# Cross attention and a quantised FFN on eight cores: the last down projection in two parts, the cuts of the maxima in dense bf16, and a new order

## The chip, the cores and the metric

One Trainium2 chip, all eight cores. Each core does the whole computation for its own 8 of 64 batches; no core talks to another. The metric is the device time in microseconds of the slowest core.

## The reference

For each batch, `x` (64 channels by 256 positions) gets a cross attention with a context of the same shape, and then an FFN. Both add to `x`.

```python
x = x + xattn(layernorm(x), ctx)      # 8 heads, rope, softmax over 256 keys
x = x + ffn(layernorm(x))             # T=256 -> 1024 -> 256

def ffn(x, w_gate, w_up, w_down):
    gate, up = mx_linear(x, w_gate), mx_linear(x, w_up)
    return mx_linear(silu(gate) * up, w_down)
# mx_linear rounds both factors in blocks of 32 that share a power of two:
# scale = 2**(floor(log2(max|block|)) - 2); q = clip(round(x/scale ...)) * scale
```

## The kernel before

**Stages.** A core's 8 batches are 4 pairs; a pair fills 128 partitions. For each pair: layer norm; projections of q and k (`project_qk`, two halves), rotation (`rope`), a cut of q and k into three bf16 parts (`high`, `rest`, `middle`, `low`), and a move of the parts by DMA into stacks, so that a bf16 matmul of 96 rows gives products as exact as float32. Pair 0's parts go straight into the stacks (`first_tiles`, tiles of two heads: SyncE loads tiles 0 and 2, ScalarE's queue 1 and 3), later pairs' over DRAM (`parts_out`, `stacks`).

Per batch and head, `scores` fill a PSUM bank, VectorE takes the maximum over the keys (`max`, L888), GpSimd cuts the 16 negated maxima of a batch into three bf16 parts (`cut_max`, four steps, L1180 and L1184), TensorE turns them (`turn_max`), ScalarE copies them out and SyncE puts them into the stack as three more rows (`load_max`). The scores are then computed once more, transposed and with the maximum taken off (`scores_t`, L582), ScalarE takes the exponential (`exp`, L740), and TensorE multiplies with v (`pv`, L594), in 16 groups of heads. There are 64 of each of `scores`, `max`, `scores_t` and `exp` on a core; number n belongs to batch n // 8.

After a pair's last `pv`: turn, divide by the sums, turn back, `project_out`, `residual`, the second layer norm (`ln2_stats`, `ln2_moments`, `ln2_scales`, `ln2_rstd`, `normalise_x2`), the rounding of x (`x_amax`, `x_power`, `x_inverse`, `x_scaled`, `x_round`, `x_quantise`), `turn_xq`. The FFN then goes in two halves of 512 inner channels; half m = 2*pair + n: `gate_up` for gate (bank M0) and for up (bank M1), `gate` (tanh on ScalarE, L817), `silu` and `inner` on VectorE, `inter_amax`, `inter_power`, `inter_inverse`, `inner_scale` (L428), `inter_round`, `inner_quantise` (L434), `turn_iq` into bank M2 and `evacuate_iq` (ScalarE). With both halves there, `down` (eight matmuls, L688, into M2), `finish` (L990) and the store. GpSimd scales and quantises the halves 0 to 5, VectorE (`VECTOR_INNER`) 6 and 7.

Beside it, the three weight matrices are quantised in six chunks of 512 KB (`w_amax`, `w_power`, `w_inverse`, `w_scaled`, `w_anchor`, `w_round`, `w_add` at L405, `w_subtract` at L1217, `w_quant` at L1222) and turned (`turn_weights`). `load_weights` entry i loads chunk i + 1.

**Order.** All is fixed by a table of steps. Every engine runs through steps 0 to 297 and does in each what is due, in the fixed order of its own loop; a step number orders the operations of one engine, and across engines only semaphores count:

```python
for step in range(STEPS):
    for n in due(step, "scores_t"):
        scores_t(n)
    for n in due(step, "scores"):
        scores(n)
```

**Banks.** PSUM has eight banks: two for `scores` (0, 1), two for `scores_t` (2, 3), one for `pv`, and M0, M1, M2 (5 to 7) for all else. `take(bank, frees=...)` makes TensorE wait until the bank's last tenant has been read: M0 is free for the next gate half when `silu` has read it, M2 after `evacuate_iq` or `finish`.

**The scales of a layer norm.** `ln1_scales` (L880, L881) and `ln2_scales` (L925, L926) on VectorE write minus the mean and the variance plus epsilon; GpSimd raises the latter to the power -1/2 (L1124, L1134) and normalises (L1129, L1139). A `cut_max` writes its bf16 parts into the upper halves of float32 words of `nm`, which have been cleared.

Of the kernel before, what the change touches and what calls it, by code (L numbers as in the profile page):

```python
# [51 lines left out]
NM = ("maximum", "rest", "high", "middle", "low")  # L52

# [19 lines left out]
    "load_weights": (3, 8, 29, 30, 48),  # L73
    "load_inputs": (4, 5, 6, 7),
    "parts_out": (40, 65, 107),
    "stacks": (23, 31, 50, 54, 82, 96, 126, 148),
    "load_max": (47, 64, 92, 118, 136, 159, 191, 206),
    "store": (254, 283, 294, 297),
# [30 lines left out]
    "evacuate_qk": (8, 9, 22, 24, 33, 34, 64, 70),
    "first_tiles": (25, 38),  # L110
    "high": (14, 31, 51, 81),
    "middle": (19, 35, 58, 97),
    "evacuate_v": (10, 13, 127, 167),
    "evacuate_max": (47, 63, 91, 113, 135, 158, 189, 205),
    "evacuate_o": (92, 110, 143, 159, 184, 208, 229, 244),
    "evacuate_back": (132, 181, 226, 255),
    "evacuate_xq": (194, 222, 256, 273),
    "gate": (197, 204, 227, 233, 258, 263, 275, 284),
    "evacuate_iq": (235, 243, 266, 270, 285, 286, 294, 296),
# [1211 lines left out]
```

## Time and profile before

| | |
|---|---|
| median of 3 runs | 136.79 us (136.65 to 137.01) |
| profiled execution, own time | 137.09 us |
| its span, slowest core (core 1) | 135.3 us |
| spans of the eight cores | 132.3 to 135.3 us |
| TensorE busy / VectorE / ScalarE / GpSimd | 104.1 / 109.8 / 81.3 / 94.5 us |

The rows further down are of core 1. Times count from the start of its span. In the chain of waits every piece released the next one. In a timeline, neighbours of one line are merged (x2), and a bracket gives the idle time before it and what ended it. A TensorE time is modelled from its pipelined matmuls.

### The profile page before, as it was taken

How to read it: one execution, taken by the hardware profiler on the slowest of the kernel's cores; microseconds unless marked ns; L12 is line 12 of the kernel's file. 1: busy time of each engine (PE TensorE's matmuls, PEld its weight loads, DVE VectorE, ACT ScalarE, POOL GpSimd, SP SyncE). 2: the span in 40 equal slices, each digit the busy share in tenths (PEclk: the TensorE clock that was granted, in tenths of full speed). 3: DMA queues.
4: the chain of work that ended last, by engine and by line, in shares of the span. 5: the costliest groups of instructions: out<-in, count | busy, mean ns of one | idle time of the engine just before them, and what ended most of it. 6: DMA issues, size and time to landing. Idle time of an engine off the chain costs nothing.

```text
span 135.3 us, 2282 instructions; the slowest of 8 cores (132.3 to 135.3 us)
## 1 busy us (share of the span) xinstructions
PE 104.1 (77%) x704; PEld 54.2 (40%) x704; DVE 109.8 (81%) x227; ACT 81.3 (60%) x154; POOL 94.5 (70%) x111
## 2 busy tenths in 40 slices
PE   0088679423689998999989999899999949495652
PEld 0066546111156334346533575443444523152330
DVE  5706997949897899699999898988969967999921
ACT  4023460940086889989979978889799621514120
POOL 7510379886999989999989885999777795155000
PEclk9999999955555999999999999999999995868655
DMA  4799404779474191348330400000000010001001
GB/s 107 154 322 255 140 7 85 185 220 208 97 246 127 27 202 43 95 126 171 62 113 0 116 8 0 0 8 4 0 2 7 0 39 0 0 0 39 12 32 39
DMA packets 13075, 11.16 MB, mean 82 GB/s; under 512 B 1531, under 2 KB 11387, under 8 KB 13063
## 3 DMA queue, kind: packets, MB, share of 16 engines
q1 hardware_dynamic: 12023, 10.61, 30.1%
q10 hardware_dynamic: 1040, 0.40, 1.5%
q8 instruction: 6, 0.10, 0.3%
q14 instruction: 6, 0.05, 0.1%
HBM read 7.21 MB, written 2.88 MB: 75 GB/s over the span
## 4 chain that ended last, share of the span: by engine, by line
PE 43%; DVE 24%; POOL 9%; issue 8%; ACT 7%; DMA 5%; ACTq 3%; DVEq 0%; POOLq 0%
DVE nm L888 10%; PE ps L610 8%; PE ps L594 8%; PE ps L568 7%; PE ps L582 6%; PE ps L670 5%; DMA k_stack<-parts_sb 5%; PE ps L688 3%; DVE q_stack L1049 3%; ACTq L457 2%; ACT probs L740 2%; ACT iq_t L776 2%; DVE w_am L1025 2%; PE ps L639 2%; POOL y L411 2%
## 5 line engine op out<-in xcount | busy, mean ns | idle before, releaser
L888 DVE TENSOR_REDUCE nm<-ps 128x2 f32<-128x512 f32 x64 | 40.9, 683 | 7.0 <-PE ps L568 6.7
L740 ACT ACTIVATE probs<-ps 128x512 f32<-128x512 f32 x64 | 36.1, 598 | 4.4 <-PE ps L582 2.9
L568 PE MATMUL ps<-k_stack,q_stack 96*128 96x256 bf16 x128 | 25.7, 299 | 7.6 <-DMA k_stack<-parts_sb 4.2
L582 PE MATMUL ps<-q_stack,k_stack 99*128 99x512 bf16 x64 | 22.8, 399 | 0.8 <-ACT probs L740 0.7
L568 PEld LDWEIGHTS ps<-k_stack,q_stack 96*128 96x128 bf16 x128 | 10.0, 103 | 22.4 <-DVE nm L888 7.9
L594 PE MATMUL ps<-probs,v_sb 128*32 128x256 f32 x256 | 18.0, 386 | 0.0
L610 PE MATMUL ps<-xn,w_attn_sb 128*128 128x256 f32 x16 | 8.9, 662 | 9.2 <-POOL xn L1129 9.2
L1217 POOL TENSOR_TENSOR w_r<-w_raw,w_anchor 128x1024 bf16<-128x1024 f32 x6 | 12.8, 2125 | 0.0
L1222 POOL TENSOR_TENSOR w_q<-w_r,w_pow 128x1024 bf16<-128x1024 bf16 x6 | 11.4, 1912 | 0.5 <-DVE w_r L1046 0.5
L1208 POOL TENSOR_TENSOR w_raw<-w_raw,w_inv 128x1024 f32<-128x1024 f32 x6 | 11.6, 1941 | 0.0
L803 ACT CAST parts_sb<-qk 128x768 bf16<-128x768 f32 (+1 forms) x8 | 5.8, 775 | 8.2 <-POOL qk L1159 6.9
L1124 POOL TENSOR_TENSOR rstd<-var,minus_half 128x1 f32<-128x1 f32 x4 | 2.6, 646 | 10.5 <-DVE var L881 10.5
L428 POOL TENSOR_TENSOR y<-inter,inv 128x512 f32<-128x512 f32 x6 | 6.4, 1060 | 4.6 <-DVE inv L976 4.5
L582 PEld LDWEIGHTS ps<-q_stack,k_stack 99*128 99x128 bf16 x64 | 6.1, 100 | 8.4 <-ACT probs L740 5.6
L610 PEld LDWEIGHTS ps<-xn,w_attn_sb 128*128 128x128 f32 x16 | 4.9, 327 | 11.4 <-issue 7.8
L817 ACT ACTIVATE tanh_sb<-ps 128x512 f32<-128x512 f32 x8 | 4.8, 598 | 7.2 <-PE ps L670 7.2
L594 PEld LDWEIGHTS ps<-probs,v_sb 128*32 128x32 f32 x256 | 6.3, 108 | 6.9 <-issue 3.7
L1180 POOL CAST nm<-nm 128x16 bf16<-128x16 f32 x16 | 6.9, 434 | 2.8 <-DVE nm L888 2.1
L610 PE MATMUL ps<-c_in,w_attn_sb 128*128 128x256 f32 x16 | 8.5, 633 | 0.0
L776 ACT COPY iq_t<-ps 128x512 bf16<-128x512 bf16 x8 | 4.7, 585 | 6.2 <-PE ps L679 6.1
L434 POOL TENSOR_TENSOR iq<-r,pow 128x512 bf16<-128x512 fp8e4 x6 | 6.4, 1074 | 2.2 <-DVE r L983 2.2
L688 PE MATMUL ps<-down_t,iq_t 128*128 128x256 bf16 x32 | 6.3, 361 | 1.7 <-ACT iq_t L776 1.5
(98 smaller groups left out, 215.8 us busy)
## 6 DMA issues: line engine op xcount, KB each, us to landing
parts_scratch<-parts_sb SPq DMA_DIRECT2D x12, 192.0 KB, 3.6
q_stack<-parts_scratch SPq DMA_DIRECT2D x12, 96.0 KB
k_stack<-parts_scratch SPq DMA_DIRECT2D x6, 192.0 KB
w_raw<-in_w_gate SPq DMA_DIRECT2D x2, 512.0 KB, 6.9
w_raw<-in_w_up SPq DMA_DIRECT2D x2, 512.0 KB, 6.7
w_raw<-in_w_down SPq DMA_DIRECT2D x2, 512.0 KB, 6.0
x_in<-in_x SPq DMA_DIRECT2D x4, 128.0 KB, 6.2
c_in<-in_ctx SPq DMA_DIRECT2D x4, 128.0 KB, 5.9
```

Source lines behind the costliest of these rows:

```text
L568: mm = nc.tensor.matmul(ps[:, S_BANK + hh, qt * T:(qt + 1) * T], q_stack[0:STACK_ROWS, slot, hh, tile, qt * P:(qt + 1) * P], k_stack[0:STA ...
L582: nc.tensor.matmul(ps[:, T_BANK + kt, :], k_stack[0:SHIFT_ROWS, slot, tile, kt * P:(kt + 1) * P], q_stack[0:SHIFT_ROWS, slot, :, tile, :], ...
L594: mm = nc.tensor.matmul(ps[32 * j:32 * j + 32, O_BANK, g * T:(g + 1) * T], v_sb[:, p % 2, kt, 8 * b + 4 * g + j, :], probs[:, quad % 2, j ...
L610: nc.tensor.matmul(ps[:, M0 + i // 2, (i % 2) * T:(i % 2 + 1) * T], w_qk[:, i, :], src, start=True, stop=True).then_inc(s_qkp, 1)
L688: mm = nc.tensor.matmul(m2_half, iq_t[:, i // 4, (i % 4) * P:(i % 4 + 1) * P], down_t[:, i, :], start=(i == 0), stop=(i == 7))
L740: nc.scalar.activation(probs[:, (n // 4) % 2, (n // 2) % 2, n % 2, :], ps[:, T_BANK + n % 2, :], ACT.Exp, scale=HD ** -0.5).then_inc(s_exp, 1)
L776: nc.scalar.copy(iq_t[:, n, :], m2_bf[:, 0:HALF]).then_inc(s_iqe, 1)
L888: nc.vector.tensor_reduce(nm[:, b, NM.index("maximum"), at:at + NQ], ps[:, S_BANK + n % 2, :].rearrange("p (q k) -> p q k", q=NQ), AX.X, A ...
L1180: return nc.gpsimd.tensor_copy(nm_as_bf16(b, to), nm[:, b, NM.index(name), :])
L1208: nc.gpsimd.tensor_tensor(blocks(chunk(w_raw, c)), blocks(chunk(w_raw, c)), spread(chunk(w_inv, c, SCALES), SCALES), ALU.mult).then_inc(s_ ...
L1217: nc.gpsimd.tensor_tensor(w_r[:, c % 2, :], chunk(w_raw, c), w_anchor[:, c % 2, :], ALU.subtract).then_inc(s_wr, 1)
L1222: nc.gpsimd.tensor_tensor(blocks(chunk(w_q, c)), blocks(w_r[:, c % 2, :]), spread(chunk(w_pow, c, SCALES), SCALES), ALU.mult).then_inc(s_w ...
```

## The change

- The last pair's `down` becomes two parts (`down_last`): four matmuls after each half's `evacuate_iq`, into the bank of `scores` 0. The last half's gate and up go to the banks of `scores_t`, and its turned values to the second bank of `scores`.
- `VECTOR_INNER` is (7,) and not (6, 7): GpSimd scales and quantises half 6.
- The bf16 parts of the maxima get a dense tile of their own, `nm_parts`; the clearing of `nm` goes.
- VectorE's `ln1_scales` and `ln2_scales` go. GpSimd adds epsilon (`ln1_var`, `ln2_var`) and subtracts the mean itself.
- The table of steps is new for every stage (300 steps).

```diff
+def inner_bank(p, n, m):
+    return T_BANK + m if (p, n) == (LAST, 1) else M0 + m
+def iq_turned(p, n):
+    return ps[:, S_BANK + 1, :].bitcast(BF16) if (p, n) == (LAST, 1) else m2_bf
+def down_out(p):
+    return ps[:, S_BANK, 0:T] if p == LAST else m2_half
...
-                take(M0 + m, frees=(s_int if m else s_hg, 2 * p + n + 1))
+                if (p, n) == (LAST, 1):
+                    pe.wait_ge(s_exp, 8 * BATCHES)
+                else:
+                    take(M0 + m, frees=(s_int if m else s_hg, 2 * p + n + 1))
...
             def turn_iq(p, n):
                 wait_inner(pe, s_iq, s_iq_v, 2 * p + n)
-                take(M2, frees=(s_iqe, 2 * p + n + 1))
+                if (p, n) == (LAST, 1):
+                    pe.wait_ge(s_max, 8 * BATCHES)
+                else:
+                    take(M2, frees=(s_iqe, 2 * p + n + 1))
...
+            def down_last(n):
+                pe.wait_ge(s_iqe, 2 * LAST + n + 1)
+                if n == 0:
+                    pe.wait_ge(s_max, 8 * BATCHES)
+                for i in range(4 * n, 4 * n + 4):
+                    mm = nc.tensor.matmul(down_out(LAST), iq_t[:, n, (i % 4) * P:(i % 4 + 1) * P], down_t[:, i, :],
+                                          start=(i == 0), stop=(i == 7), skip_group_check=True)
+                if n == 1:
+                    mm.then_inc(s_dn, 1)
...
-                nc.vector.tensor_scalar(minus_mean2[:, :], mv2[:, 0:1], -1.0, None, ALU.mult)
-                nc.vector.tensor_scalar(var2[:, :], mv2[:, 1:2], EPS, None, ALU.add).then_inc(s_var2, 1)
+            def ln2_var(p):
+                pool.wait_ge(s_mv2, p + 1)
+                nc.gpsimd.tensor_scalar(var2[:, :], mv2[:, 1:2], EPS, None, ALU.add).then_inc(s_var2, 1)
...
-                nc.gpsimd.tensor_scalar(xn2[:, :], x2[:, p, :], minus_mean2[:, :], rstd2[:, :],
-                                        ALU.add, ALU.mult).then_inc(s_xn2, 1)
+                nc.gpsimd.tensor_scalar(xn2[:, :], x2[:, p, :], mv2[:, 0:1], rstd2[:, :],
+                                        ALU.subtract, ALU.mult).then_inc(s_xn2, 1)
...
+        nm_rest = sb("nm_rest", [P, 2, NQ * HEADS])
+        nm_parts = sb("nm_parts", [P, 2, PARTS, NQ * HEADS], BF16)
...
+                high, middle, low = (nm_parts[:, b, r, :] for r in range(PARTS))
-                    nm_round(b, "maximum", "high").then_inc(s_nmh, 1)
+                    nc.gpsimd.tensor_copy(high, maximum).then_inc(s_nmh, 1)
...
-VECTOR_INNER = (2 * PAIRS - 2, 2 * PAIRS - 1)
+VECTOR_INNER = (2 * PAIRS - 1,)
```

Of the new table, the orders that matter below (an arrow reads "then"):

```text
SyncE queue    before: ..., chunk 1, x 2, ctx 2, x 3, ctx 3, chunk 2, first tiles 0, chunk 3, chunk 4, first tiles 1, parts_out 1, load_max 0, chunk 5, stacks 2, 3, load_max 1, parts_out 2
               after:  ..., x 2, ctx 2, x 3, ctx 3, chunk 1, chunk 2, chunk 3, first tiles 0, chunk 4, first tiles 1, parts_out 1, load_max 0, stacks 2, 3, chunk 5, parts_out 2, load_max 1
VectorE start  before: w_amax 0, first_rotation 2, 3, w_power 0, ln1_stats 2, ln1_moments 2, first_rotation 4, 5, 6, ln1_stats 3, w_amax 1, ..., w_amax 2, max 0..5, w_power 2, max 6, 7, w_round 0, w_amax 3, w_add 0, max 8..15, w_amax 4, w_round 1, 2, w_inverse 2, w_add 1, w_power 3, max 16
               after:  w_amax 0, ln1_stats 2, ln1_moments 2, ln1_stats 3, first_rotation 2, ln1_moments 3, first_rotation 3, 4, 5, 6, w_power 0, w_inverse 0, w_amax 1, 2, 3, max 0, 1, w_power 1, max 2, w_power 2, w_inverse 1, max 3..5, w_round 0, max 6, 7, w_add 0, max 8..12, w_amax 4, max 13, 14, w_inverse 2, w_round 1, 2, w_power 3, max 15, w_power 4, w_inverse 3, 4, w_add 1, max 16
GpSimd start   before: rest 1, w_scaled 1, low 1, ln1_rstd 3, cut_max 0, normalise_x 3, cut_max 1, 2, 3, rope of pair 2, w_subtract 0, cut_max 4
               after:  rest 1, rope of pair 2 (first), low 1, rope (rest), cut_max 0, 1, 2, 3, w_scaled 1, w_subtract 0, rest 2, low 2, cut_max 4..7, rope of pair 3, w_scaled 2, w_subtract 1, cut_max 8
               later, after: ..., x_scaled 0, w_quant 4, x_quantise 0, ln2 and normalise_x2 of pair 1, cut_max 28
TensorE        before: scores 15, scores_t 0, 1, project_qk 6, scores_t 2, 3, project_qk 7, scores 16
               after:  scores 14, project_qk 6, scores_t 0, 1, scores 15, project_qk 7, scores_t 2, 3, turn_max 1, scores 16
               later, after: scores 59, ..., pv 20, 21, turn_xq 0, scores 63, scores_t 48, 49, gate_up 0
ScalarE start  before: high 0, middle 0, evacuate_qk 2, 3, first tiles 0; later exp 0, 1, middle 2, exp 2
               after:  high 0, evacuate_qk 2, middle 0, evacuate_qk 3, first tiles 0; later w_anchor 1, middle 2, exp 0, 1, evacuate_qk 6, 7, exp 2
TensorE end    before: gate_up 12, 13 (half 6), down 1, gate_up 14, 15 (half 7), turn_iq 4, 5, down 2, turn_iq 6, 7, down 3
               after:  gate_up 12, 13, 14, down 1, gate_up 15, turn_iq 4, 5, down 2, turn_iq 6, 7, down_last 0, 1
VectorE end    before: inter_amax 6, finish 1, inter_power 6, inter_round 5, inter_inverse 6, silu 7, inner_scale 6, inner 7, inter_round 6, inter_amax 7, inter_power 7, inner_quantise 6, inter_inverse 7, finish 2, inner_scale 7, inter_round 7, inner_quantise 7, finish 3
               after:  inter_amax 6, inter_round 5, silu 7, finish 1, inter_power 6, inter_inverse 6, inner 7, inter_amax 7, inter_power 7, inter_inverse 7, inner_scale 7, inter_round 6, inter_round 7, finish 2, inner_quantise 7, finish 3
```

## Rows read from the trace of the kernel before

**Rows 1.** Page, parts 1 and 2: busy shares, and GB/s in 40 slices of 3.38 us

```profile
PE 104.1 (77%) x704; PEld 54.2 (40%) x704; DVE 109.8 (81%) x227; ACT 81.3 (60%) x154; POOL 94.5 (70%) x111
...
GB/s 107 154 322 255 140 7 85 185 220 208 97 246 127 27 202 43 95 126 171 62 113 0 116 8 0 0 8 4 0 2 7 0 39 0 0 0 39 12 32 39
```

**Rows 2.** Windows: stretch, length, busy us of each engine, clock, DMA share, GB/s

```profile
28.00:44.00 16.00, 10.78 (x34) 5.39 (x35) 12.60 (x20) 5.86 (x10) 13.82 (x18) 0.50 0.65 171
44.00:100.00 56.00, 53.57 (x473) 25.92 (x470) 50.68 (x102) 49.59 (x96) 49.15 (x54) 1.00 0.25 59
...
123.00:136.00 13.00, 5.20 (x33) 2.86 (x31) 6.54 (x15) 2.61 (x5) 1.04 (x1) 0.61 0.09 32
```

**Rows 3.** Chain of waits, 22 to 45 us: start, us, what

```profile
22.89 6.65 DMA k_stack<-parts_sb
...
31.86 1.13 DVE w_am L1025
32.99 1.13 DVE w_raw L405
```

**Rows 4.** Timeline, 0 to 30 us, DMA issues of the SyncE queue

```profile
9.61 0.43 SPq L477 DMA_DIRECT2D w_raw<-in_w_up  x1
...
18.22 1.48 SPq L457 DMA_DIRECT2D q_stack<-parts_sb  x2
...
22.58 0.57 SPq L477 DMA_DIRECT2D w_raw<-in_w_up  x1
```

**Rows 5.** Timeline, 30 to 45 us: start, us, engine, line, operation

```profile
30.24 1.29 DVE L888 TENSOR_REDUCE nm<-ps 128x2 f32<-128x512 f32 x2 [1.97 <-PE ps L568]
...
32.70 0.20 POOL L1180 CAST nm<-nm 128x16 bf16<-128x16 f32 x1
...
32.98 1.22 POOL L1184 TENSOR_TENSOR nm<-nm 128x16 bf16<-128x16 f32 x1
...
40.15 1.07 ACT L740 ACTIVATE probs<-ps 128x512 f32<-128x512 f32 x2
```

**Rows 6.** Groups by line and form: busy us, mean ns of one, idle before

```profile
L1180 POOL CAST nm<-nm 128x16 bf16<-128x16 f32 x16 | 6.9, 434 | 2.8 <-DVE nm L888 2.1
...
L1134 POOL TENSOR_TENSOR rstd<-var,minus_half 128x1 f32<-128x1 f32 x4 | 2.3, 576 | 1.4 <-DVE var L926 1.3
...
L872 DVE BATCH_NORM_STATS2 bn<-x_in 128x6 f32<-128x256 f32 x4 | 1.6, 407 | 0.0
...
L926 DVE TENSOR_SCALAR var<-mv 128x1 f32<-128x1 f32 x4 | 0.6, 145 | 0.0
```

**Rows 7.** Groups of the page, GpSimd's weight steps

```profile
L1217 POOL TENSOR_TENSOR w_r<-w_raw,w_anchor 128x1024 bf16<-128x1024 f32 x6 | 12.8, 2125 | 0.0
L1222 POOL TENSOR_TENSOR w_q<-w_r,w_pow 128x1024 bf16<-128x1024 bf16 x6 | 11.4, 1912 | 0.5 <-DVE w_r L1046 0.5
```

**Rows 8.** Timeline, 118 to 136 us

```profile
119.86 1.92 PE L688 MATMUL ps<-down_t,iq_t 128*128 128x256 bf16 x8
...
121.69 0.69 DVE L964 TENSOR_REDUCE am<-inter 128x16 f32<-128x512 f32 x1
...
122.67 0.60 ACT L817 ACTIVATE tanh_sb<-ps 128x512 f32<-128x512 f32 x1 [2.94 <-PE ps L670]
...
123.20 1.04 POOL L434 TENSOR_TENSOR iq<-r,pow 128x512 bf16<-128x512 fp8e4 x1 [0.73 <-DVE r L983]
...
123.90 0.89 DVE L428 TENSOR_TENSOR y<-inter,inv 128x512 f32<-128x512 f32 x1
...
125.46 1.45 PE L688 MATMUL ps<-down_t,iq_t 128*128 128x256 bf16 x8 [0.77 <-ACT iq_t L776]
...
127.45 0.68 DVE L428 TENSOR_TENSOR y<-inter,inv 128x512 f32<-128x512 f32 x1
...
129.38 0.61 PE L679 MATMUL ps<-ident,iq 128*128 128x128 bf16 x4 [1.11 <-DVE iq L434]
...
130.75 1.86 PE L688 MATMUL ps<-down_t,iq_t 128*128 128x256 bf16 x8 [0.77 <-ACT iq_t L776]
```

More of the change, by code:

```diff
@@ L50 @@
 SLOTS = 4
-NM = ("maximum", "rest", "high", "middle", "low")
 BLOCK = 32
@@ L72 @@
 AT = {
[L73 to L78, printed above, removed]
+    "load_weights": (7, 8, 9, 28, 56),
+    "load_inputs": (3, 4, 5, 6),
+    "parts_out": (36, 59, 107),
+    "stacks": (24, 29, 48, 51, 78, 99, 126, 149),
+    "load_max": (47, 68, 95, 116, 145, 161, 187, 209),
+    "store": (256, 286, 296, 299),
@@ L104 @@
     "exp": (
[3 rows of a table removed]
-    ),
[L109 to L119, printed above, removed]
@@ L120 @@
-    "evacuate_weights": (107, 121, 175, 186, 239, 245),
[3 rows of a table added]
+    ),
+    "evacuate_qk": (9, 10, 22, 24, 30, 31, 58, 62),
+    "first_tiles": (25, 36),
+    "high": (19, 28, 48, 79),
+    "middle": (23, 32, 52, 100),
+    "evacuate_v": (11, 13, 133, 169),
+    "evacuate_max": (47, 66, 94, 113, 144, 160, 186, 208),
+    "evacuate_o": (93, 115, 146, 154, 191, 206, 232, 246),
+    "evacuate_back": (140, 177, 228, 256),
+    "evacuate_xq": (200, 217, 257, 275),
+    "gate": (204, 211, 229, 238, 260, 265, 277, 281),
@@ L147 @@
-    "inter_round": (225, 238, 247, 255, 275, 283, 288, 295),
-    "inner_quantise": (227, 239, 255, 256, 279, 284, 291, 296),
-    "finish": (254, 281, 293, 297),
-    "w_add": (42, 60, 122, 143, 179, 195),
-    "w_round": (40, 56, 58, 87, 114, 141, 142, 160, 169, 193, 194, 223),
-    "w_anchor": (36, 54, 112, 139, 150, 155),
-    "normalise_x": (3, 14, 24, 42),
-    "rest": (33, 56, 89),
-    "low": (38, 61, 103),
-    "normalise_x2": (171, 207, 243, 262),
-    "w_scaled": (30, 35, 80, 111, 116, 136),
@@ L158 @@
-    "w_subtract": (51, 63, 129, 147, 187, 199),
-    "w_quant": (93, 98, 154, 162, 208, 229),
-    "w_amax": (13, 24, 29, 41, 54, 77),
-    "w_power": (16, 26, 37, 61, 85, 86),
-    "w_inverse": (27, 28, 59, 109, 110, 111),
-    "x_power": (177, 212, 246, 264),
-    "x_inverse": (178, 214, 248, 265),
-    "inter_power": (217, 219, 239, 249, 268, 276, 282, 290),
-    "inter_inverse": (220, 221, 240, 251, 271, 277, 284, 292),
-    "first_rotation": (8, 9, 14, 15, 19, 20, 22),
-    "rope": (25, 27, 29, 46, 48, 49, 69, 72, 76),
@@ new lines @@
+    "ln2_moments": (169, 195, 236, 261),
+    "ln2_var": (170, 197, 242, 262),
+    "x_amax": (176, 202, 244, 265),
+    "x_scaled": (185, 209, 250, 270),
+    "x_round": (194, 211, 253, 271),
+    "x_quantise": (196, 212, 255, 272),
+    "silu": (207, 212, 230, 240, 262, 273, 280, 284),
+    "inner": (210, 213, 237, 246, 263, 275, 281, 288),
+    "inter_amax": (214, 218, 241, 250, 266, 276, 282, 289),
+    "inner_scale": (223, 227, 256, 257, 275, 279, 288, 292),
+    "inter_round": (227, 238, 257, 258, 279, 283, 293, 294),
@@ new lines @@
+    "inner_quantise": (231, 240, 258, 265, 281, 284, 294, 296),
+    "finish": (256, 285, 295, 299),
+    "w_add": (41, 61, 108, 151, 173, 203),
+    "w_round": (38, 54, 55, 86, 106, 142, 144, 162, 163, 185, 186, 225),
+    "w_anchor": (34, 50, 97, 128, 151, 163),
+    "normalise_x": (3, 15, 23, 24),
+    "rest": (30, 51, 89),
+    "low": (35, 56, 103),
+    "normalise_x2": (172, 201, 244, 264),
+    "w_scaled": (28, 45, 73, 120, 128, 135),
+    "w_subtract": (48, 78, 113, 154, 177, 213),
+    "w_quant": (92, 97, 145, 163, 187, 234),
@@ new lines @@
+    "w_amax": (13, 26, 27, 28, 50, 87),
+    "w_power": (24, 31, 33, 56, 58, 118),
+    "w_inverse": (25, 34, 53, 59, 60, 134),
+    "x_power": (182, 206, 248, 267),
+    "x_inverse": (184, 209, 249, 269),
+    "inter_power": (219, 220, 245, 252, 268, 277, 286, 290),
+    "inter_inverse": (221, 222, 247, 254, 274, 278, 287, 291),
+    "first_rotation": (9, 10, 18, 20, 21, 22, 23),
+    "rope": (25, 26, 27, 32, 36, 38, 64, 67, 69),
+    "ln1_rstd": (2, 14, 21, 22),
+    "ln2_rstd": (171, 198, 243, 263),
@@ L728, in _ @@
                 for p in due(step, "down"):
-                    down(p)
+                    if p < LAST:
+                        down(p)
+                    else:
+                        down_last(p - LAST)
                 for i in due(step, "turn_weights"):
@@ L1058, in _ @@
                     ln1_moments(p)
-                for p in due(step, "ln1_scales"):
-                    ln1_scales(p)
                 for p in due(step, "invert"):
@@ L1070, in _ @@
                     ln2_moments(p)
-                for p in due(step, "ln2_scales"):
-                    ln2_scales(p)
                 for p in due(step, "x_amax"):
```

127 lines of the change are left out of this document (55 added, 72 removed), and 24 rows, old and new, of the table AT.

## The prediction

> **What bounds the kernel now.** I read the page's busy shares first: no engine is full, VectorE with 81% is the busiest [rows 1]. So I cut the span into stretches. Between 44 and 100 us all four engines are busy 88 to 96% of the time [rows 2]: TensorE, VectorE, ScalarE and GpSimd hand work to each other in an order that is written out by hand, and no one of them can be called the bound. The two ends are different, and there the change can be priced.
>
> In the first stretch the chain of waits shows a transfer of 6.65 us, from 22.89 to 29.54, then two maxima, then 1.13 us of a weight's block maxima (L1025) and 1.13 us of a weight addition (L405) on VectorE, and only then the first maximum of the second batch, at 34.12 [rows 3]. The transfer brings the last tile of the first batch's stacks. The SyncE queue issued two 512 KB weight chunks back to back from 22.58, about when the tile's own pieces went out [rows 4], and the DMA moved 220 and 208 GB/s in the slices from 27.1 to 33.8 [rows 1]. So the first exponentials start at 40.15 [rows 5], late in a span of 135.
>
> In the last stretch one half of one pair runs alone from engine to engine: turn (129.38, 0.61), copy out of the bank, eight matmuls of the down projection (130.75, 1.86) and the final addition [rows 8]. The mean clock there is 0.61, mostly the lower level, 1.2 GHz [rows 2], and nothing hides any of it.
>
> **The change part by part: the start.** (1) The weight chunks. Chunk 3, issued at 22.58 now, goes out behind chunk 2, which left at 9.61 [rows 4]; chunk 1 gives way to the inputs of pairs 2 and 3. One of the two chunks ahead of the last tile is gone: 512 KB at 220 GB/s is 2.4 us, if all of it stood in front; nothing, if the tile's own small pieces set its time. I take 1.6, nearer the full figure, because the DMA moves data all through that time, and only 7 GB/s in the slice from 16.9 to 20.3 [rows 1], where chunk 3 now fits.
> (2) Against it: two statistics (0.42 us each) and one aggregation of later pairs now stand before `first_rotation 2` [rows 6], and ScalarE copies half of the second pair's projection before `middle 0`. VectorE loses what stood between the later steps, so the tile loads, issued from 18.22 [rows 4], go out some 0.7 us later on SyncE and 0.3 on ScalarE. Scores 0 slip by 0.7. Maxima 0 to 5 slip with them, but VectorE waited 1.97 us for the last tile [rows 5], and that covers it; only the 0.3 counts. Net of (1) and (2): 1.3 us sooner, between 2.1 sooner and 0.7 later.
> (3) `w_amax 3` moves from behind maximum 7 to ahead of maximum 0, into time in which VectorE waits for tiles: 1.13 of the path [rows 3], call it 1.2 with its issue. Its data come with (1); were they late, the whole 1.2 would come back.
> (4) `w_power 4`, `w_inverse 3` and `w_inverse 4` are pulled ahead of maximum 16: an estimate of 0.2 each from how short the 128x1 ones are [rows 6], 0.6 later.
> (5) The cuts of the maxima. GpSimd finishes pair 1's `low` and pair 2's rotation before `cut_max 0`, so `normalise_x 3` no longer splits the first cuts. Then TensorE does one projection while it would wait for a maximum. ScalarE has `middle 2` and the last projection's copies ahead of exponentials 0 and 2; GpSimd must have cut the rest by then, which I get at about 37.4, and exponential 0 at 38.7 against 40.2. This agrees with the sum of the VectorE steps.
> Start: -1.3 - 1.2 + 0.6 = -1.9; I take -1.8. At scores 16 all four engines have the same work behind them before and after, so the lead is clean there. Range 2.5 sooner to 0.5 later.
>
> **Dense bf16 parts.** A cast of 128x16 has a mean of 434 ns [rows 6], but one without a neighbour takes 0.20, as at 32.70; the long ones are like the 1.22 us of L1184 at 32.98 [rows 5], beside VectorE's L405, which ran to 34.12 [rows 3]. It is the neighbour that makes them long, not the stride of the output. Dense writes leave that neighbour in place: I take 0, with at most 0.1 us on each of 24 writes to gain, covered by GpSimd's other work, and nothing to lose. The transposed read and the clearing that goes are worth nothing either: neither is on the chain.
>
> **Scales on GpSimd.** Eight times two VectorE operations of 0.15 leave [rows 6], some 0.2 a pair. GpSimd gains eight additions of 128x1, a form that the trace lacks on GpSimd. Bounds: nothing, and its power of the same shape, 0.58 [rows 6]. I take 0.2, as a short cast. With one more hand-over in its place, that is 0.1 more than now on pair 3's chain, which I leave out of the sum, 0.4 in the worst case and 0.2 less in the best. Behind the wait for moments GpSimd holds only the same pair's power and normalisation.
>
> **The middle (44 to 106 us).** The order is new and the work the same. With all engines near full [rows 2] neither a gain nor a loss follows from the sums of their work. I take 0, and bounds of 1.5 sooner and 2.0 later: what a single GpSimd weight step costs when it gets in the way, 2.1 or 1.9 [rows 7].
>
> **The tail.** (a) Gate and up of the last half get banks of their own. Now the last gate matmuls follow `down 1` (119.86, 1.92), since their bank is freed late, and the last tanh starts at 122.67 [rows 8]; with the gate ahead of `down 1` the tanh comes 2 us sooner, at 120.7. VectorE, busy with the block maxima of half 6 to 122.4 [rows 8], is what is late next, so this gives only 0.1 by itself. The new waits, for all exponentials and all maxima, were met 20 us before.
> (b) Half 6's scaling and quantising leave VectorE: 0.89 for the scaling, 0.7 for the other [rows 8]. GpSimd does such a step in 1.04; it is idle from 124.24 on [rows 2, 8]. Of the 1.6, 0.3 comes back: `finish 2` stands ahead of the last quantise and `down 2` (125.46, 1.45) can't end much sooner. The last quantise would end 1.3 sooner, at 128.0.
> (c) But VectorE's scaling took 0.89 us at 123.90, when GpSimd's quantise ran from 123.20 to 124.24, and 0.68 alone at 127.45 [rows 8]: an operation with two inputs in SBUF is held while GpSimd works. GpSimd's quantise 6 needs `inter_round 6`, which now stands behind VectorE's last scaling; I get it at 127.05 to 128.1, over the last quantise. That then ends at 128.8, so only 0.5 of the 1.3 is left. The Trainium skill says why (SBUF — State Buffer, "Who interferes with whom"): a VectorE instruction with two SBUF inputs and a GpSimd instruction that reads SBUF exclude each other for a whole instruction, whichever began first; by that rule the tail gives 1.4, without it 1.8, and the case's rows agree with the rule.
> (d) The first four of the last eight matmuls run while the last copy is made: half of 1.86, 0.93 off the path. Turn and copy stay.
> Tail: -0.5 - 0.9 = -1.4; between -2.1 and -0.5.
>
> **Sum.** Against the profiled execution's own time, 137.09: 137.09 - 1.8 - 1.4 = 133.9. That execution is 0.3 above the median of the runs, 136.79; the same 3.2 off the median gives 133.6, my forecast.
>
> **Rivals.** *Only the tail pays* (20%): the middle hands the start's lead back, as a transfer or a cut comes no sooner. For it: TensorE is busy 96% between 44 and 100 [rows 2]. Against it: all engines, GpSimd too, are ahead at scores 16. Time 136.79 - 1.4 = 135.4.
> *Both, and the clock* (10%): TensorE had 0.50 of its clock, 1.2 GHz, from 28 to 44 us, after waits for tiles, and 0.61 at the end [rows 2]; with its work denser there the full clock comes back sooner. Up to another 1.5: 132.1.
> *No effect* (6%): the start gives nothing because the tile's own pieces set its landing, the tail gives 0.5, the middle takes it back: 136.8.
> *Slower* (14%): GpSimd's weight steps now stand before links that TensorE waits for in order. `w_subtract 1` (2.1) is ahead of `cut_max 8`, and `w_quant 4` (1.9) ahead of `x_quantise 0`, behind whose turn now stand scores 63 and the scores of batches 6 and 7 [rows 7]. If both are late by their full length, the middle loses 4.0, more than the 3.2: 137.6. It decides from a combined loss of 3.2 on. Against it: I find `x_quantise 0` done about 4.6 us after scores 59, and TensorE has some 4.5 us to do until then; and GpSimd is 2 us ahead when it comes to `w_subtract 1`.
>
> **How the numbers follow.** 50% for the forecast; the cases above take the rest. About 0.3% (0.4 us) is what a measurement can tell from no change. Faster by more: 50 + 20 + 10 = 80%; within: 6%; slower: 14%. The range goes from 131.8 (the start at 2.3, the tail at 1.8, most of the clock) to 136.4; above it lie no effect and slower, under 20% with the far end below. The forecast's own range is 132.3 to 135.0.
>
> **What would show it.** In the profile after: scores 8 by 32 us and maximum 8 by 32, not 34.1; exponential 0 before 39; GpSimd's casts still 0.20; the last gate's tanh before 121.5 on the old scale, and VectorE's last quantise held until GpSimd's ends; four down matmuls after the last copy, 0.9 us. I am wrong if the last tile lands no sooner than 29, or if the stretch from scores 16 to the last exponential is over 1 us longer than now.

## The result: 5% slower, and the profile after

| | before | after |
|---|---|---|
| median | 136.72 us (136.64 to 137.01, 4 runs) | 143.89 us (143.35 to 145.48, 4 runs) |
| ratio after / before | | 1.054, 95% interval 1.045 to 1.063 |
| span of the slowest core, its execution's own time | 135.3 (core 1), 137.09 | 141.9 (core 6), 144.29 |
| spans of the eight cores | 132.3 to 135.3 | 137.9 to 141.9 |

The forecast was 133.6, with a range of 131.8 to 136.4. The sign is wrong, and no rival came near: the slow one ended at 137.6. Medians are of all executions; ratios and intervals leave out those in which the cores of one die ran longer at a lower clock.

The page of the kernel after, parts 1 and 2, beside [rows 1]. GpSimd is busy for 8.9 us more (94.5 before). Eight small additions (2.1 us by their groups) and one half's scaling and quantising (2.2) are less than half of that:

```profile
PE 105.7 (75%) x701; PEld 53.2 (37%) x704; DVE 110.6 (78%) x209; ACT 81.2 (57%) x154; POOL 103.4 (73%) x120
...
GB/s 119 159 325 210 253 13 70 209 66 195 70 161 282 147 0 111 0 41 208 96 111 6 115 3 0 0 3 5 3 2 0 5 2 37 0 0 0 37 37 37
```

By stage, the slowest core of each: maximum 16 starts at 45.35 (44.34 before), the last exponential ends at 110.67 (104.00), the span ends at 141.9 (135.3). So 1.0 us is lost in the start, 5.7 between maximum 16 and the last exponential, and the tail is as long as it was.

Where it went, in the groups of after by line and form, core 6. The first two lines are the normalisations; the last two are a TensorE and a VectorE line that waited for them (9.2 us for TensorE and 0.2 for VectorE before):

```profile
L1166 POOL TENSOR_SCALAR xn<-x,mv,rstd 128x256 f32<-128x256 f32 x4 | 6.0, 1493 | 0.6 <-POOL rstd L1161 0.5
L1152 POOL TENSOR_SCALAR xn<-x_in,mv,rstd 128x256 f32<-128x256 f32 x4 | 5.4, 1359 | 0.5 <-PE ps L621 0.3
...
L1209 POOL CAST nm_parts<-nm 128x16 bf16<-128x16 f32 x8 | 2.7, 340 | 1.1 <-DVE nm L915 1.1
...
L1157 POOL TENSOR_SCALAR var<-mv 128x1 f32<-128x1 f32 x4 | 0.9, 229 | 0.7 <-DVE mv L948 0.7
...
L621 PE MATMUL ps<-xn,w_attn_sb 128*128 128x256 f32 x16 | 8.5, 634 | 10.6 <-POOL xn L1152 10.6
...
L952 DVE TENSOR_REDUCE am<-xn 128x8 f32<-128x256 f32 x4 | 1.7, 420 | 5.0 <-POOL xn L1166 5.0
```

The same two lines in the kernel before (the prediction had no row for them):

```profile
L1139 POOL TENSOR_SCALAR xn<-x,minus_mean,rstd 128x256 f32<-128x256 f32 x4 | 2.2, 555 | 0.6 <-POOL rstd L1134 0.5
L1129 POOL TENSOR_SCALAR xn<-x_in,minus_mean,rstd 128x256 f32<-128x256 f32 x4 | 2.2, 552 | 0.4 <-PE ps L610 0.2
```

One tile in, one out, two scalars per partition: the same work. Only the first operation is another, a subtraction where an addition was, and an instruction that took 0.55 us takes 1.23 when nothing is beside it and up to 2.3 when something is. Windows of the kernel after, beside [rows 2] (44 to 60 is new; the last line is core 1):

```profile
28.00:44.00 16.00, 11.02 (x36) 4.62 (x35) 15.01 (x26) 8.79 (x17) 14.05 (x15) 0.55 0.58 141
44.00:60.00 16.00, 14.16 (x75) 5.05 (x75) 11.29 (x17) 9.06 (x18) 13.63 (x15) 0.68 0.34 93
44.00:100.00 56.00, 51.68 (x415) 24.30 (x416) 46.79 (x83) 43.01 (x81) 45.70 (x54) 0.91 0.24 64
...
44.00:60.00 16.00, 14.26 (x124) 5.91 (x128) 14.00 (x23) 12.44 (x24) 15.03 (x17) 1.00 0.39 109
```

That is the second thing to see: TensorE, which had its full clock from 44 us on [rows 2], falls back towards 1.2 GHz between 44 and 60. The mean there is 1.00 on cores 1, 4 and 7, whose spans are 137.9 to 138.1, and 0.68 to 0.79 on the other five, at 139.7 to 141.9. The three cores with the full clock are still 2.6 us or more above every core of the kernel before, so the clock is not the whole of the loss.

Ahead of the fall TensorE waits for GpSimd's cut of the second batch: 1.42 us on core 6, whose clock then is 0.50 from 46 to 56 us. On core 1 the same wait is 1.53, and its clock stays at 1.00, so the wait alone does not decide it. Core 6, then core 1:

```profile
44.75 0.24 PE L639 MATMUL ps<-ident,nm_parts 128*48 128x128 bf16 x1 [1.42 <-POOL nm_parts L1218]
46.00:56.00 10.00, 9.88 (x51) 3.39 (x55) 6.57 (x11) 4.26 (x8) 8.86 (x11) 0.50 0.36 94
...
44.44 0.24 PE L639 MATMUL ps<-ident,nm_parts 128*48 128x128 bf16 x1 [1.53 <-POOL nm_parts L1218]
46.00:56.00 10.00, 9.11 (x77) 3.47 (x75) 9.24 (x15) 7.22 (x15) 9.64 (x10) 1.00 0.36 96
```

The third is where the chain of waits runs. Part 4 of the page, before and then after (the chain after is followed back to 31.8 us only), and four pieces of the chain after. GpSimd has 25% of the span in it, not 9%. Its weight steps (L1231, `w_subtract`) stand in it between links: the one at 88.32 splits the cut of a batch's maxima, whose turn (L639) TensorE can start only at 90.62:

```profile
PE 43%; DVE 24%; POOL 9%; issue 8%; ACT 7%; DMA 5%; ACTq 3%; DVEq 0%; POOLq 0%
...
PE 26%; POOL 25%; DVE 12%; issue 10%; ACT 3%; POOLq 1%; DVEq 0%
...
79.45 2.14 POOL w_r L1231
...
85.34 2.27 POOL xn L1166
...
88.32 2.08 POOL w_r L1231
90.62 0.24 PE ps L639
```

In the timeline, core 6: the first tiles are issued at 20.09, not 18.22 [rows 4]; the normalisations of pairs 1, 2 and 3 stand ahead of pair 2's rotation; and the one at 85.34 takes 2.27, beside a weight addition that started at 85.29. The last tile of the first batch lands at 29.54, as it did before [rows 3], and maximum 8 starts at 34.23 (34.1 before), since the weight addition ahead of it takes 2.30 beside GpSimd's work:

```profile
15.04 1.23 POOL L1152 TENSOR_SCALAR xn<-x_in,mv,rstd 128x256 f32<-128x256 f32 x1
...
18.15 1.74 POOL L1152 TENSOR_SCALAR xn<-x_in,mv,rstd 128x256 f32<-128x256 f32 x1
...
20.09 1.48 SPq L468 DMA_DIRECT2D q_stack<-parts_sb  x2
20.22 1.23 POOL L1152 TENSOR_SCALAR xn<-x_in,mv,rstd 128x256 f32<-128x256 f32 x1 [0.33 <-PE ps L621]
...
29.54 0.14 PEld L579 LDWEIGHTS ps<-k_stack,q_stack 96*128 96x128 bf16 x2 [0.53 <-DMA k_stack<-parts_sb]
...
32.00 2.30 DVE L416 TENSOR_TENSOR w_raw<-w_raw,w_anchor 128x1024 f32<-128x1024 f32 x1
34.23 1.27 DVE L915 TENSOR_REDUCE nm<-ps 128x2 f32<-128x512 f32 x2
...
85.29 1.22 DVE L416 TENSOR_TENSOR w_raw<-w_raw,w_anchor 128x1024 f32<-128x1024 f32 x1
85.34 2.27 POOL L1166 TENSOR_SCALAR xn<-x,mv,rstd 128x256 f32<-128x256 f32 x1
...
133.95 1.30 PE L717 MATMUL ps<-down_t,iq_t 128*128 128x256 bf16 x8 [0.77 <-ACT iq_t L808]
...
134.84 1.16 POOL L445 TENSOR_TENSOR iq<-r,pow 128x512 bf16<-128x512 fp8e4 x1 [1.78 <-DVE r L1006]
...
135.29 0.43 DVE L1013 SCALAR_TENSOR_TENSOR out_sb<-ps,x 128x256 f32<-128x256 f32 x1 [0.19 <-PE ps L717]
135.63 0.92 DVE L445 TENSOR_TENSOR iq<-r,pow 128x512 bf16<-128x512 fp8e4 x1
...
136.06 1.16 PE L697 MATMUL ps<-ident,iq 128*128 128x128 bf16 x8 [0.81 <-POOL iq L445]
136.70 1.13 ACT L808 COPY iq_t<-ps 128x512 bf16<-128x512 bf16 x2 [2.90 <-PE ps L697]
137.34 1.89 PE L706 MATMUL ps<-down_t,iq_t 128*128 128x256 bf16 x8
```

The last lines answer to [rows 8]: the turns of halves 6 and 7 come as one group of eight, so do the copies, and all eight matmuls of the last down projection (1.89) run after them, as before.

### The profile page after: what moved, and what is told of

It reads as the page before. It is cut to its first block, busy times and chain, and to the rows that moved or that the text cites. A ratio compares the mean times of both kernels' runs of the same rounds, so it can differ in the third digit from the quotient of the medians.

```text
span 141.9 us, 2269 instructions; the slowest of 8 cores (137.9 to 141.9 us)
## 1 busy us (share of the span) xinstructions
PE 105.7 (75%) x701; PEld 53.2 (37%) x704; DVE 110.6 (78%) x209; ACT 81.2 (57%) x154; POOL 103.4 (73%) x120
## 4 chain that ended last, share of the span: by engine, by line
PE 26%; POOL 25%; DVE 12%; issue 10%; ACT 3%; POOLq 1%; DVEq 0%
PE ps L579 7%; PE ps L605 6%; PE ps L593 5%; POOL w_r L1231 4%; DVE nm L915 4%; POOL xn L1166 3%; POOL iq L445 2%; PE ps L651 2%; POOL rstd L1161 2%; POOL nm_rest L1212 2%; POOL nm_parts L1218 1%; POOL nm_parts L1209 1%; PE ps L706 1%; POOL w_q L1236 1%; POOL w_raw L1222 1%
## 5 line engine op out<-in xcount | busy, mean ns | idle before, releaser
L915 DVE TENSOR_REDUCE nm<-ps 128x2 f32<-128x512 f32 x64 | 41.6, 682 | 8.5 <-PE ps L579 7.9
L579 PE MATMUL ps<-k_stack,q_stack 96*128 96x256 bf16 x128 | 28.2, 321 | 8.8 <-DVE nm L915 7.1
L593 PE MATMUL ps<-q_stack,k_stack 99*128 99x512 bf16 x64 | 23.8, 411 | 0.5 <-ACT probs L772 0.3
L605 PE MATMUL ps<-probs,v_sb 128*32 128x256 f32 x256 | 19.6, 412 | 0.1
L1231 POOL TENSOR_TENSOR w_r<-w_raw,w_anchor 128x1024 bf16<-128x1024 f32 x6 | 12.8, 2129 | 1.5 <-DVE w_raw L416 1.5
L439 POOL TENSOR_TENSOR y<-inter,inv 128x512 f32<-128x512 f32 x7 | 7.5, 1088 | 3.8 <-DVE inv L999 3.8
L445 POOL TENSOR_TENSOR iq<-r,pow 128x512 bf16<-128x512 fp8e4 x7 | 7.5, 1077 | 3.5 <-DVE r L1006 3.5
L416 DVE TENSOR_TENSOR w_raw<-w_raw,w_anchor 128x1024 f32<-128x1024 f32 x6 | 8.4, 1396 | 0.0
L818 ACT ACTIVATE qk_raw<-ps,tables_sb 128x256 f32<-128x256 f32 x8 | 3.3, 471 | 8.3 <-PE ps L621 8.3
L621 PE MATMUL ps<-c_in,w_attn_sb 128*128 128x256 f32 x16 | 7.7, 578 | 0.0
L1048 DVE TENSOR_REDUCE w_am<-w_raw 128x32 f32<-128x1024 f32 x6 | 7.1, 1204 | 0.0
```

What stands on the lines that cost most here:

```text
L416: ops.tensor_tensor(y, y, w_anchor[:, c % 2, :], ALU.add).then_inc(done, 1)
L439: ops.tensor_tensor(blocks(y2[:, n, :]), blocks(inter[:, n, :]), spread(inv2[:, n, :], 16), ALU.mult).then_inc(done, 1)
L445: ops.tensor_tensor(blocks(iq[:, n, :]), blocks(r2[:, n, :]), spread(pow2[:, n, :], 16), ALU.mult).then_inc(done, 1)
L579: mm = nc.tensor.matmul(ps[:, S_BANK + hh, qt * T:(qt + 1) * T], q_stack[0:STACK_ROWS, slot, hh, tile, qt * P:(qt + 1) * P], k_stack[0:STA ...
L593: nc.tensor.matmul(ps[:, T_BANK + kt, :], k_stack[0:SHIFT_ROWS, slot, tile, kt * P:(kt + 1) * P], q_stack[0:SHIFT_ROWS, slot, :, tile, :], ...
L605: mm = nc.tensor.matmul(ps[32 * j:32 * j + 32, O_BANK, g * T:(g + 1) * T], v_sb[:, p % 2, kt, 8 * b + 4 * g + j, :], probs[:, quad % 2, j ...
```

## The experiments

Each was timed in rounds against the kernel before, which stood at 136.6 to 136.9 (e16: one execution, for its rows).

| run | us | ratio (95%) |
|---|---|---|
| e1_add | 139.15 | 1.017 (1.014 to 1.021) |
| e2_vector_scales | 140.93 | 1.027 (1.019 to 1.034) |
| e3_subtract_before | 143.75 | 1.053 (1.050 to 1.057) |
| e4_dense_and_tail | 136.77 | 0.999 (0.997 to 1.002) |
| e5_order_before | 138.04 | 1.010 (1.006 to 1.013) |
| e6_start_after | 140.74 | 1.030 (1.026 to 1.033) |
| e7_start_before | 143.02 | 1.049 (1.044 to 1.054) |
| e8_mended_tail | 135.82 | 0.994 (0.991 to 0.996) |
| e9_tail_round | 135.55 | 0.993 (0.990 to 0.996) |
| e10_chunk3_early | 134.52 | 0.983 (0.981 to 0.985) |
| e11_chunk3_amax3 | 134.71 | 0.985 (0.982 to 0.988) |
| e12_ln2_subtract | 140.91 | 1.031 (1.029 to 1.034) |
| e13_start_sync_vector | 143.46 | 1.051 (1.047 to 1.055) |
| e14_start_rest | 141.82 | 1.038 (1.035 to 1.041) |
| e15_best | 134.44 | 0.984 (0.981 to 0.987) |
| e16_forms | 138.04 (one run) | |

**The form of the normalisation.** e1 is the changed kernel with the old operation; it normalises x plus the mean:

```diff
-    ... mv1[:, p, 0:1], rstd1[:, p, :], ALU.subtract, ALU.mult)
+    ... mv1[:, p, 0:1], rstd1[:, p, :], ALU.add, ALU.mult)
```

> Changed kernel with add in place of subtract in GpSimd's two normalisations, same operands (so x plus the mean is normalised, not x minus the mean). If the form (subtract, multiply) is what made them slow: 0.55 us again and not 1.23, GpSimd busy 5.5 us less. If it is the operand (the mean read out of the aggregate's pair): 1.23 stays. Theory A (the slow form makes most of the loss, in all pairs): 138.5, 5 us below the changed kernel. Theory B (the new order loses by itself, the form costs only its 0.7 at the start and 0.7 in pair 3's chain): 142.3.

e2 keeps the result: minus the mean and the epsilon come from VectorE again, in the changed order.

> Changed kernel with both scales of a layer norm back on VectorE and add and multiply on GpSimd, as before; the new order, dense parts and the tail stay. Theory A: as e1 or 0.3 to 1 us better, since a hand-over and 2 us of GpSimd go too: 137.5 to 138.2. Theory B: 142.

It was expected at 137.5 to 138.2 and came to 140.93, above e1. The two intervals overlap, and the profiled executions took 139.28 and 139.17, so whether the scales are better on VectorE in the new order stays open.

e3 is the kernel before with the subtract form in both norms, and nothing else but a wait that keeps the mean from being overwritten:

```diff
-    ... minus_mean2[:, :], rstd2[:, :], ALU.add, ALU.mult)
+    ... mv2[:, 0:1], rstd2[:, :], ALU.subtract, ALU.mult)
```

> Kernel before with only the normalisations changed to subtract and multiply, with the mean read from the aggregate (VectorE still writes its scales). Theory A: each 1.23 us, time 136.7 + 4 to 5 = 141. Theory B: only the places on the path: 136.7 + 1.4 to 2 = 138.5.

e12 has it in the second norm alone.

> The kernel before, with the subtract form in the second layer norm alone (four instructions; the same output). With both it cost 6.8 us for eight instructions that took 0.67 longer each. Theory 'each one stands in a chain that all engines follow': the start's share in that run was 2.8 (first exponential at 42.99, not 40.15) and belongs to the first norm, so the second alone costs the rest, 4.0: 140.8. Rival 'only the last pair's is on the path': 0.7 to 1.5, 138.

The normalisations of e1, and then of e3:

```profile
L1166 POOL TENSOR_SCALAR xn<-x,mv,rstd 128x256 f32<-128x256 f32 x4 | 3.3, 820 | 0.6 <-POOL rstd L1161 0.5
L1152 POOL TENSOR_SCALAR xn<-x_in,mv,rstd 128x256 f32<-128x256 f32 x4 | 2.7, 683 | 0.5 <-PE ps L621 0.3
...
L1140 POOL TENSOR_SCALAR xn<-x,mv,rstd 128x256 f32<-128x256 f32 x4 | 4.9, 1224 | 0.6 <-POOL rstd L1135 0.5
L1130 POOL TENSOR_SCALAR xn<-x_in,mv,rstd 128x256 f32<-128x256 f32 x4 | 4.9, 1222 | 0.4 <-POOL rstd L1125 0.2
```

With the same operands e1 is back at 0.56 for most of them; its means are higher because the new order puts one of each four beside VectorE's work (1.61 and 1.06). So it is not the mean read out of the aggregate. The form alone, in the old kernel, costs 5.3%, as much as the whole change; in the changed kernel, taking it away gives back 3.6% (1.054 to 1.017). Eight instructions, each 0.67 longer (5.4 us of GpSimd), cost 7 us: more than one for one. The second norm's four, 2.7 us of work, cost 4.2. The rival that only the last pair's is on the path falls.

e16 asks which operation is slow. Its groups on GpSimd:

> A run for the rows of GpSimd alone. In the mended kernel with chunk 3 early, the first layer norm multiplies by the deviation and then subtracts (multiply, subtract; not the norm), the second subtracts alone, with one scalar and no multiplication. In the runs before (subtract, multiply) took 1.23 us for 128x256 and (add, multiply) 0.55. If any subtraction with a scalar per partition is slow on GpSimd, both rows are at 1.2 or the second a little under it. If only the pair beginning with a subtraction is slow, both are near 0.55. If it goes by operations that aren't commutative in first place, the first is 0.55 and the second 1.2.

```profile
L1168 POOL TENSOR_SCALAR xn<-x_in,rstd,minus_mean 128x256 f32<-128x256 f32 x4 | 4.9, 1221 | 0.4 <-POOL rstd L1163 0.2
L1178 POOL TENSOR_SCALAR xn<-x,minus_mean 128x256 f32<-128x256 f32 x4 | 3.7, 929 | 0.6 <-POOL rstd L1173 0.5
```

(multiply, subtract) takes 1.22, like (subtract, multiply); a subtraction alone 0.93; only (add, multiply) 0.55. So every form seen with a subtraction by a scalar per partition is slow, wherever it stands, even alone. An addition alone, a multiplication alone or two multiplications were not run, so it stays open whether the subtraction is what is slow or (add, multiply) is what is quick.

**The tail and the dense parts**, with the order of before ahead of them, and the scales on VectorE:

> Kernel before with the dense parts and the last pair's tail (own banks, down in two parts, half 6 on GpSimd, its order), the order before that and the scales as before. By the prediction's tail: 136.7 - 1.4 = 135.3, dense 0. Rival: VectorE's last quantise is held by GpSimd's and the second turn waits for the first, so less than 0.5 is left: 136.3 or more.

Nothing came of it. In its trace the last tanh starts at 120.49, 2.2 sooner (1.8 counted from the last exponential), as forecast; but `down 2` starts at 126.15 and takes 1.86, `finish 2` (128.06) stands ahead of the last quantise (128.40; before 128.63), and the turn of half 6 waits for `finish 2`, since both use bank M2. e8 mends that:

```diff
 def down_out(p):
+    if p == LAST - 1:
+        return ps[:, O_BANK, 0:T]
     return ps[:, S_BANK, 0:T] if p == LAST else m2_half
...
-    "finish": (254, 285, 295, 297)
+    "finish": (254, 285, 296, 297)
```

> The kernel before with the dense parts and the tail of the change, and that tail mended: the down projection of pair 2 goes to the bank of pv, which is free, so the turn of half 6 has no bank to wait for, and the final addition of pair 2 stands behind the last quantise on VectorE. In the run without the mending this addition stood at 128.06, 0.4 us, ahead of the last quantise, and the turns of halves 6 and 7 came together at 128.63. Theory: the turn of half 6 and its copy run under half 7's rounding, so the first half of the last down projection is hidden (0.9 us) and the last quantise comes 0.35 sooner: 136.77 - 1.2 = 135.6. Rival: TensorE runs at 1.2 GHz in the tail and the two last halves end together anyway, 0.3 at most: 136.5.

0.6%, some 0.85 us. Its last quantise starts sooner but is held until GpSimd's of half 6 has ended: 1.42 us, not 0.68. e9 moves one rounding as well (`inter_round` 6 from step 294 to 289):

> The mended tail with one more move on VectorE: the rounding of half 6 (0.4 us) goes from behind the scaling of half 7 to behind the block maxima of half 7. In the run before GpSimd had scaled half 6 by 124.21 and then waited 1.75 us for that rounding, so its quantise ended at 127.12 and both turns came together. Theory: GpSimd's quantise now runs from about 124.9 to 126, VectorE's scaling of half 7 is held until then (0.3 to 1.2 us), turn and copy of half 6 and the first four of the last matmuls are hidden: 0.9 sooner than the mended tail, 0.9937 x 136.8 - 0.9 = 135.0. Rival: holding the scaling of half 7 eats it all, since the last quantise comes that much later: 135.9.

No difference from e8 can be told. Its timeline says why (core 4): half 6 is quantised by 126.1, but TensorE has just begun `down 2`, 1.89 us for eight matmuls, and turns 6 and 7 follow together. And GpSimd's quantise held a VectorE operation of 128x16 for 1.04 us that takes 0.17 alone:

```profile
124.89 0.17 DVE L1010 TENSOR_SCALAR pow<-am 128x16 int32<-128x16 int32 x1
125.05 1.04 POOL L451 TENSOR_TENSOR iq<-r,pow 128x512 bf16<-128x512 fp8e4 x1 [0.60 <-DVE r L1022]
125.09 1.04 DVE L1015 TENSOR_SCALAR inv<-pow 128x16 int32<-128x16 int32 x1
...
125.89 1.89 PE L724 MATMUL ps<-down_t,iq_t 128*128 128x256 bf16 x8 [0.68 <-ACT iq_t L815]
...
127.57 1.14 PE L703 MATMUL ps<-ident,iq 128*128 128x128 bf16 x8
```

**Scales on GpSimd, and the order.** e5 is e1 with the order of e4, the old one with the tail's new steps. e6 and e7 have one half of the order each, cut at scores 16. All three normalise x plus the mean.

> The changed kernel with the order of the kernel before (its tail order included) and the normalisations in the add form; epsilon is still added on GpSimd. The normalisation is x plus the mean instead of x minus the mean, so the output is another. Theory 'order': of the 2.2 us that the changed kernel with add keeps over the kernel before (139.15 to 136.94), nothing is due to the four plus four small additions on GpSimd, so this gives 136.9, as the dense parts and the tail gave 136.77. Theory 'scales': the additions on GpSimd cost by themselves, in steps that hold up the weights' steps behind them; then 138 or more.

> As the run before, but with the changed kernel's order up to the scores of batch 2 (scores 16), and the order of the kernel before from there on. Add form again. Theory 'the start's lead is real and is kept by the old middle': the prediction's 1.8 us come out, 135.1. Theory 'the start pays nothing': 136.9, with maximum 16 near 44. Theory 'the start itself is what loses' (TensorE's clock is low when the middle begins, or one engine is behind at scores 16): 138 to 139.

> The other half: the order of the kernel before up to scores 16, the changed kernel's from there on, its tail included. Add form again. If the new middle is what loses: 138.5 to 140. If the new middle is as good as the old: 136.9. If the loss comes only when the two go together: also 136.9, and the run before too.

From e4 to e5 the small additions on GpSimd cost 1.0%, not nothing. From e5 to e1 the new order costs 0.8%. But either half of it alone costs far more, 2.0% and 3.9%: a half of the new order doesn't fit the other half of the old, and the 0.8% can't be laid on one of them. e13 and e14 cut the new start once more, by engines (old middle, x plus the mean):

> The run 'start of the change, old middle' (140.74) and 'old order' (138.04), both with add and with epsilon on GpSimd, are 2.7 apart. Here SyncE and VectorE alone have the changed start; TensorE, ScalarE and GpSimd have the old one. If the links of those three are what loses: the early chunk 3 pays as it did (1.5), 136.6 or so, TensorE's clock 1.00 between 44 and 60 on all cores. If VectorE's order loses (weight steps and statistics in front): 139.5 or more.

> The other half of the changed start: TensorE, ScalarE and GpSimd in its order, SyncE and VectorE in the old one. If the projections, rotation and low part of pair 2 ahead of the cuts of batch 1 are what loses, by a gap in TensorE's work behind which its clock falls: 140.5 to 142, with a clock of 0.8 to 0.9 between 44 and 60 on most cores. If not: 138.

Each loses, and by more (4.1% and 2.8% over e5) than the two together (e6, 2.0%), so these runs can't say which engine's order loses. In e6 the first exponential is no later (39.54 to 40.00 on the eight cores, 39.33 to 41.58 in e5); the loss comes behind it. What the runs share is, for one, TensorE's clock. Between 44 and 60 us its mean is 0.95 to 1.00 on every core but one (0.91) in all of e3, e4, e5, e8 to e12 and e15, which have the old order but for one or two steps; with the new one or a part of it (after, e1, e2, e6, e7, e13, e14), at least four of the eight cores, and mostly seven or eight, are between 0.68 and 0.89. In e6 the one core that keeps the full clock (core 6, 134.9) is as short as those of e5 (133.6 to 136.0), the others go up to 138.7; but in e7 such a core too takes 137.0. For another, GpSimd's share of the chain of waits: 24% in e1 and 27% in e2, with the whole new order, 13 to 18% in e6, e7, e13 and e14, and 9 to 12% in the kernel before, e3, e5 and e12. No run here parts the two. The window of e13's slowest core, with TensorE busy for 12.19 us of 16 and its clock at 0.79:

```profile
44.00:60.00 16.00, 12.19 (x76) 4.55 (x74) 10.80 (x18) 10.52 (x23) 12.27 (x13) 0.79 0.33 79
```

**The start.** On the mended tail, e10 moves weight chunk 1 behind the inputs and chunk 3 behind chunk 2; e11 also has the block maxima of chunk 3 ahead of maximum 0 (the last two lines are e11's alone):

```diff
-    "load_weights": (3, 8, 29, 30, 48),
-    "load_inputs": (4, 5, 6, 7),
+    "load_weights": (7, 8, 9, 30, 48),
+    "load_inputs": (3, 4, 5, 6),
-    "w_amax": (13, 24, 29, 41, 54, 77),
+    "w_amax": (13, 24, 29, 30, 54, 77),
```

> The mended tail (0.9937 of the kernel before), with one thing of the changed start: on the SyncE queue weight chunk 1 goes behind the inputs of pairs 2 and 3, and chunk 3 goes out right behind chunk 2, ahead of the first tiles, not in the midst of them. The prediction priced this at 1.6 sooner: 134.3, with the last tile of the first batch landing 1.6 sooner than in the mended tail. Rival 'own pieces': the tile's landing is set by when its own pieces are issued, and chunk 4 still goes out in front: 0 to 0.3, 135.8. Rival 'crowding': chunk 3 now takes the place of inputs or of the first pair's work at 10 us, and the start is later: 136.3.

> As the run before, and the block maxima of weight chunk 3 (1.2 us of VectorE) stand ahead of maximum 0, not between maximum 7 and maximum 8. The prediction priced this at another 1.2 sooner: 133.1. Rival: the time given back at maximum 8 is lost again at the addition to weight chunk 0 or at the cut of batch 1, since TensorE's clock and GpSimd set when the first exponentials can start, so less than 0.4 is left: 134.3 less 0.4, or with the rival of the run before 135.5.

The chain of e10 has this in place of the 6.65 of [rows 3]; in e8 it was 6.09, from 22.75:

```profile
22.86 4.94 DMA k_stack<-parts_sb
27.85 0.62 PE ps L585 x2
```

The tile lands 1.0 sooner than in e8, and the ratio falls by 1.1%, 1.45 us: near the prediction's 1.6. What the edit evens out is the cores: the first exponential starts at 37.70 to 39.44 on those of e8 and at 37.88 to 38.75 on those of e10. The edit also puts chunk 1 behind the inputs, so the gain isn't that of chunk 3 alone. e11 adds nothing. Its maximum 8 is 0.9 sooner (31.41, not 32.29), but the addition to weight chunk 0 moves with it. In e10 it held the last step of GpSimd's cut (1.22); now it holds the normalisation of pair 3 (1.47, not 0.55), and TensorE turns the cut at 32.76, no sooner than in e10 (32.55):

```profile
30.27 1.22 DVE L422 TENSOR_TENSOR w_raw<-w_raw,w_anchor 128x1024 f32<-128x1024 f32 x1
...
30.45 1.47 POOL L1168 TENSOR_SCALAR xn<-x_in,minus_mean,rstd 128x256 f32<-128x256 f32 x1 [0.16 <-POOL rstd L1163]
...
32.76 0.27 PE L645 MATMUL ps<-ident,nm_parts 128*48 128x128 bf16 x1 [2.19 <-issue]
```

e15 puts e9 and e10 together:

> The kernel before with the dense parts, the change's tail mended (free bank for down 2, final addition of pair 2 last, rounding of half 6 ahead of the scaling of half 7) and weight chunk 3 ahead of the first tiles; scales on VectorE, add form. Alone the pieces gave 0.9926 (tail) and, on the tail without the rounding's move, 0.9831. Theory: they add, 0.9831 less 0.001: 134.3. Rival: with the start sooner, the rounding's move turns out worth nothing or costs 0.3: 134.8.

It equals e10. The version to keep is e10 or e15: 1.6 to 1.7% faster than the kernel before, with its order but for the tail and the early loads, its scales on VectorE and its add form.

## Why the prediction was wrong

**The step that failed** is "Scales on GpSimd". It priced what was added (eight small additions) and what left VectorE, and never the instruction that stayed and changed its operation: (add, multiply) to (subtract, multiply). Its worst case was 0.4 us; the form costs 3.6% in the changed kernel, 4.9 us, and 5.3% in the old one. The prediction rests on no row of the normalisation. As the trace had no subtraction with a scalar per partition on GpSimd, it wanted bounds like every unknown form. The additions were under-priced too: 0.1 reckoned and left out of the sum, 0.4 at worst; 1.4 us from e4 to e5. In the new order the same move, between e2 and e1, shows no cost.

The rest of the difference, by ratios: 1.4 for the additions and 1.0 for the order; the dense parts and the tail are at -0.1. With the form's 4.9 they make up the 7.4 us that 1.054 stands for, but for rounding. They must, as each run starts from the last one's kernel; that is no proof of the single shares, and the form's is another (5.3%) on the old kernel.

**The signs.** Both of the prediction's own signs of being wrong came: the last tile landed at 29.54, not before 29, and from maximum 16 to the last exponential the kernel after takes 65.3 us, not 59.7. Exponential 0 starts at 41.36, not before 39.

**The start.** -1.6 for chunk 3: near in size when alone (-1.45), with the tile 1.0 sooner. In after it is taken back, as the first tiles go out at 20.09, not 18.22 (the prediction had 0.7 later); without the slow form (e1) they go out at 18.68. -1.2 for `w_amax 3`: right at maximum 8, given back at the cut of batch 0, since the addition behind it moved on to GpSimd's normalisation. "At scores 16 all four engines have the same work behind them before and after, so the lead is clean there": wrong. In e1, without the slow form, the first exponential of the slowest core starts at 39.95 (40.15 before), not at 38.7. And the rows are of the slowest core, which is late there: over the eight cores it starts at 37.88 to 40.15 before and at 39.38 to 39.98 in e1, so most cores lost time in the start, some of it by the additions (e5, with the old start: 39.33 to 41.58).

**The middle.** 0, bounds -1.5 to +2.0. The net of the whole order (1.0) is inside them. The rival *Slower* named GpSimd's weight steps ahead of links that TensorE waits for, and the chain of after shows them there; their share of the loss wasn't measured. The clock stood in a rival as a gain only; it was a loss. That the clock's fall costs the time is read from the cores of one run beside each other, and was not shown by itself.

**The tail.** -1.4; measured 0.0 (e4). (a) the earlier tanh: right, and worth as little as said. (b) and (c): the last quantise was held as forecast in after (0.92, not 0.68) and in e8 (1.42). The 1.8 "without it" doesn't follow from the prediction's own terms, 1.3 and 0.93, which give 2.2. The Trainium skill's rule of the prediction's (c) (SBUF — State Buffer, "Who interferes with whom") agrees there and in the start. But `finish 2` took the gain, which the prediction had put at 0.3. (d) the hidden half of the last down projection: wrong, it was hidden neither in after nor in e4, e8, e9 or e15. The half needs turn and copy 6 early, but the turn stands behind `down 2`, which takes 1.86 to 1.89 us in e4, e8 and e9 (1.45 before), and the copy behind the turn. In after GpSimd's quantise of half 6 itself ends only at 136.00.

**Dense parts.** The casts' typical 0.20 is what it was, as predicted, and all steps of the cuts together take 12.7 us on GpSimd in the kernel before and in e4. That they are worth 0 in time is seen only together with the tail.
